# Operands of small VectorE operations moved from SBUF to PSUM: the last batch's reciprocal root and the threshold of a search

## The chip, the cores and the metric

The kernel runs on one core of a Trainium2 chip. A core has five engines that matter here: TensorE (PE, with its weight loads PEld), VectorE (DVE), ScalarE (ACT), GpSimd (POOL) and SyncE (SP), which issues most DMAs. SBUF is the working memory of 128 partitions, and PSUM is the memory of 8 banks that TensorE writes. The metric is the device time of one execution in microseconds (us), as the median of several runs. Lower is better.

## The reference

One transformer layer over 8 batches of 512 tokens with 128 features: attention, a layer norm, a mixture of experts, a layer norm. Cut to what matters here:

```
x = _layernorm(x + attention(x))                     # 16 heads of 8, rope, causal softmax
scores = softmax(xf @ gate_weight.T).T               # 8 experts x 4096 tokens
vals, idx = top_k(scores.reshape(-1), 2 * 4096)      # the 8192 largest of all 32768 scores
gate = zeros.at[expert, token].add(vals)
out = sum_e gate[e] * (gelu(xf @ W1[e] + b1[e]) @ W2[e] + b2[e])
shared = gelu(xf @ Ws1 + bs1) @ Ws2 + bs2
x = _layernorm(x + out + shared)

def _layernorm(x, eps=1e-05):
    return (x - mean(x)) / sqrt(var(x) + eps)
```

## The kernel before, in words

Every engine has its own program, written out by hand in the order in which it runs, and the engines meet at semaphores. The order is fixed by the loops in the source: no scheduler decides anything. There are two parts. `attention` walks over the batches. `experts` then does the shared expert, the search for the top 8192 scores, and the experts.

The change lies at the seam of the two, in the first 70 us of `experts`. Two things run there side by side.

**The shared expert**, in a loop over t = 0 to 7 (512 tokens each). For each t, TensorE does four groups of three matmuls (`up`, L1257; f = 0 to 3) into PSUM banks 0 to 3; ScalarE applies gelu twice to each bank (L1138 to `h`, L1141 to `hh`, which is `h` rounded); GpSimd subtracts the two (`hl = h - hh`, L1092, a two-input operation on SBUF of 512 elements in each partition); and one step later TensorE does the twelve matmuls of `shared_down(t - 1)` (L1239) from `hh` and `hl` into bank 4. ScalarE copies bank 4 out (L1130).

**The last batch's attention tail**, which the attention loop did for the other batches but which for batch 7 is put between the steps of the shared expert (`tail[...]`). VectorE adds the residual (`res`, L312), takes the moments (L318, L323), and then computes 1/sqrt(var + eps) for 4 columns per partition. It has no root of its own: it makes a guess from the bits of the number (`rstd_guess`, L130 to L135) and improves it three times (`rstd_step`, L142, L144, L146). These are 13 operations of 4 elements per partition on the SBUF tile `nw`. Each but one is followed by `dve.drain()`, which lets no later VectorE operation start before the earlier one has written. Then four operations write the normalised `xn` (L335, 128 elements each, no drain between them). TensorE transposes `xn` in `pe_x1` (L249). That stands in TensorE's order after `shared_down(0)` and ahead of everything of t = 2, so TensorE waits there until `xn` is done. ScalarE copies the transposed block (L268, L269), TensorE makes the logits (L255), ScalarE takes the exponential (L273, for which it loads another table and then loads the gelu table again), and VectorE makes the scores (L342 to L353).

**The search** finds the bits of the 8192nd largest score, two bits in each of 15 rounds, from t = 2 on, three rounds for each t. `count_round` (L1384) builds four trial thresholds from the one found so far (`thr`, one number in each partition) and the round's bit patterns (`steps`), both in SBUF, and counts the scores at or over three of them (L1388). TensorE adds the counts over the partitions (`total`, L1210, into bank 7, columns 0 to 3). `end_round` compares with 8192 (L1394) and takes the largest trial that holds (L1396), which is written to `thr`. In TensorE's order `total` stands after f = 1 and after f = 3 of the `up` groups and after `shared_down`, so TensorE waits there for VectorE's counts if they are late:

```
                    if f in (1, 3) and (r := round_at(t, f // 2)) is not None:
                        total(r)
...
                if t > 0:
                    shared_down(t - 1)
...
                if (r := round_at(t, 2)) is not None:
                    total(r)
```

After round 15 `count_ties` and `select` mark the chosen scores, and the expert part starts from them.

Of the kernel before, what the change touches and what calls it, by code (L numbers as in the profile page):

```python
# [13 lines left out]
ALU = mybir.AluOpType  # L14
ACT = mybir.ActivationFunctionType
AX = mybir.AxisListType
# [3 lines left out]
U32 = mybir.dt.uint32  # L20
I32 = mybir.dt.int32

P = 128
# [6 lines left out]
NC = S // P  # L30
# [7 lines left out]
EPS = 1e-5  # L38
# [59 lines left out]
ROUNDS = 15  # L98
TRIES = 4
# [27 lines left out]
def rstd_guess(nc, dve, var, work):  # L127

    v, h, y, minus_half = (work[:, k, :] for k in range(4))
    nc.vector.tensor_scalar(v, var, EPS, None, ALU.add)  # L130
    dve.drain()
    nc.vector.tensor_scalar(h.bitcast(U32), v.bitcast(U32), 1, None, ALU.logical_shift_right)
    nc.vector.tensor_scalar(minus_half, v, -0.5, None, ALU.mult)
    dve.drain()
    nc.vector.tensor_scalar(y.bitcast(I32), h.bitcast(I32), -1.0, float(0x5F3759DF), ALU.mult, ALU.add)  # L135
    dve.drain()


def rstd_step(nc, dve, work):

    _, h, y, minus_half = (work[:, k, :] for k in range(4))
    nc.vector.tensor_tensor(h, y, y, ALU.mult)  # L142
    dve.drain()
    nc.vector.tensor_tensor(h, h, minus_half, ALU.mult)  # L144
    dve.drain()
    nc.vector.scalar_tensor_tensor(y, h, 1.5, y, ALU.add, ALU.mult)  # L146
    dve.drain()


def moe_layer(nc, xT, xr, early, late, w1, w2, table, out):  # L150
# [62 lines left out]
def tail_stages(nc, kept):  # L213
# [104 lines left out]
            nc.vector.bn_stats(bst[:, c, :], res[:, c, :])  # L318
        dve.drain()

    def dve_guess(dve):
        for c in range(NC):
            nc.vector.bn_aggr(bag[:, c, :], bst[:, c, :])  # L323
        dve.drain()
        rstd_guess(nc, dve, bag[:, :, 1], nw)

    def dve_to_pool():
# [565 lines left out]
def experts(nc, kept):  # L893
# [10 lines left out]
    with ctx:  # L904
        def sb(name, shape, dt=F32):
            return ctx.enter_context(nc.sbuf_tensor(name, shape, dt))

        def sem(name):
            return ctx.enter_context(nc.semaphore(name))

        tab = sb("tab", [P, sum(w for _, w in TABLE)])
        (iota, below, prior, own, own_prior, fulls, tile, minus_w, slot, spare, expert, rest, chunk) = (
            tab[:, sum(w for _, w in TABLE[:k]):sum(w for _, w in TABLE[:k + 1])] for k in range(len(TABLE)))
        ones = sb("ones", [P, P])
        before = sb("before", [P, P])
# [5 lines left out]
        thr, need = sb("thr", [P, 1]), sb("need", [P, 1])  # L921
        trial, cand, count = (sb(n, [P, TRIES]) for n in ("trial", "cand", "count"))
# [22 lines left out]
        h = sb("h", [P, NF, S])  # L945
# [45 lines left out]
        def round_at(t, place):  # L991

            r = 3 * (t - SEARCH) + place - 1
            return r if t >= SEARCH and 0 <= r <= ROUNDS else None
# [7 lines left out]
        JOBS = len(ORDER)  # L1002
        width = [S if d is not None else W for d, _ in ORDER]
        job_of = [i for i, (d, _) in enumerate(ORDER) if d is None]

        def tile_at(i):
# [372 lines left out]
        @block.vector  # L1379
        def _(dve):  # L1380
            flat = score[:].rearrange("p c e -> p (c e)")

            def count_round(r):
                nc.vector.tensor_tensor(trial[:].bitcast(U32), thr[:].bitcast(U32).to_broadcast([P, TRIES]),  # L1384
                                        steps[:, r, :].bitcast(U32), ALU.bitwise_or)
                dve.drain()
                for k in range(1, TRIES):
                    last = nc.vector.tensor_scalar(hit[:, k - 1, :], flat, trial[:, k:k + 1], 0.0, ALU.is_ge, ALU.add,  # L1388
                                                   accum_out=count[:, k:k + 1])
                last.then_inc(counted, 1)  # L1390

            def end_round(r):
                dve.wait_ge(totalled, r + 1)
                nc.vector.scalar_tensor_tensor(cand[:], pe_ps[:, 7, 0:TRIES], float(TOPK), trial[:], ALU.is_ge, ALU.mult)  # L1394
                dve.drain()
                nc.vector.tensor_reduce(thr[:], cand[:], AX.X, ALU.max)  # L1396
                dve.drain()

            def count_ties():
# [24 lines left out]
            def search(r):  # L1424

                if r is None:
                    return
                if r == ROUNDS:
                    select()
                    return  # L1430
                end_round(r)
                if r + 1 < ROUNDS:
                    count_round(r + 1)
                else:
                    count_ties()
# [3 lines left out]
            for t in range(NT):  # L1439
                if t == 0:  # L1440
                    for c in range(NC):
                        tail["dve_values"](dve, LAST, c, 4 + c)
                if t == SEARCH:
                    tail["dve_logits"](dve, LAST, 6)
                    tail["dve_scores"](dve, LAST)
                    count_round(0)
                search(round_at(t - 1, 2))
                for place in range(2):
                    search(round_at(t, place))
                    if (t, place) == (0, 1):  # L1450
                        tail["dve_residual"](dve, LAST, 6)
                        tail["dve_sums"](dve)
                        tail["dve_guess"](dve)
                        for _ in range(3):
                            rstd_step(nc, dve, kept["nw"])
                        tail["dve_norm"](dve, LAST, kept["nw"][:, 2, :])


# [170 lines left out]
            for part in range(2):  # L1629
                some = slice(HALF * part, HALF * (part + 1))  # L1630
                for b in range(4 * part, 4 * part + 4):
                    dve.wait_ge(fin_in[b], 16)
                    cols = slice(NC * b, NC * (b + 1))
                    nc.vector.tensor_tensor(fin[:, cols, :], fin[:, cols, :], back[:, cols, :].bitcast(F32), ALU.add)
                    dve.drain()
                    for c in range(NC * b, NC * (b + 1)):
                        nc.vector.bn_stats(bst2[:, c, :], fin[:, c, :])  # L1637
                dve.drain()
                for c in range(HALF * part, HALF * (part + 1)):
                    nc.vector.bn_aggr(bag2[:, c, :], bst2[:, c, :])  # L1640
                dve.drain()
                rstd_guess(nc, dve, bag2[:, some, 1], nw2[:, :, some])
                for _ in range(3):
                    rstd_step(nc, dve, nw2[:, :, some])
                nc.vector.scalar_tensor_tensor(shift2[:, some], bag2[:, some, 0], -1.0, nw2[:, 2, some], ALU.mult, ALU.mult)\
                  .then_inc(fin_stat, 1)
                dve.drain()
# [71 lines left out]
```

## Time and profile before

| what | us |
|---|---|
| median of 3 runs | 828.19 |
| lowest and highest of them | 827.25, 833.21 |
| the profiled execution, its own time | 832.39 |
| its span from the first to the last instruction | 830.7 |
| TensorE busy | 716.2 |
| VectorE busy | 576.8 |
| ScalarE busy | 526.4 |
| GpSimd busy | 447.1 |
| part of it that this case is about | about 466 to 530 |

The profiled execution is one more execution, with its own time; 1.7 us of it lie outside the span. The profile gives the start and length of every instruction on every engine, what ended an engine's idle time before it ("<-" and the releaser), and the clock that TensorE was granted. An instruction of VectorE that waits for something inside the engine's own data path, and not for a semaphore, is not shown as idle time: its row is simply longer than that of the same instruction elsewhere. So the same line is to be compared at several places.

### The profile page before, as it was taken

How to read it: one execution, taken by the hardware profiler on the slowest of the kernel's cores; microseconds unless marked ns; L12 is line 12 of the kernel's file. 1: busy time of each engine (PE TensorE's matmuls, PEld its weight loads, DVE VectorE, ACT ScalarE, POOL GpSimd, SP SyncE). 2: the span in 40 equal slices, each digit the busy share in tenths (PEclk: the TensorE clock that was granted, in tenths of full speed). 3: DMA queues.
4: the chain of work that ended last, by engine and by line, in shares of the span. 5: the costliest groups of instructions: out<-in, count | busy, mean ns of one | idle time of the engine just before them, and what ended most of it. 6: DMA issues, size and time to landing. Idle time of an engine off the chain costs nothing. (4 is left out here: it accounts for less than half of the span.)

```text
span 830.7 us, 16216 instructions
## 1 busy us (share of the span) xinstructions
PE 716.2 (86%) x4873; PEld 519.9 (63%) x4873; DVE 576.8 (69%) x1605; ACT 526.4 (63%) x1078; POOL 447.1 (54%) x646
## 2 busy tenths in 40 slices
PE   4799999999999999989997678889999799799910
PEld 1566665665656656656564455688888688688810
DVE  2767777776777776767763656658877587687656
ACT  1267757666667566666767565528878587778804
POOL 5255546644656456555545755431776577667520
PEclk8689999999999999999999979999999999999975
DMA  3412224215232142332410900081756476657243
GB/s 100 101 33 52 59 51 122 66 36 137 51 120 52 31 127 58 80 82 51 110 33 15 290 15 1 1 325 26 207 157 187 130 190 187 186 139 193 23 115 101
DMA packets 52903, 83.88 MB, mean 101 GB/s; under 512 B 10560, under 2 KB 35008, under 8 KB 47840
## 3 DMA queue, kind: packets, MB, share of 16 engines
q1 hardware_dynamic: 42624, 75.17, 30.9%
q0 software_dynamic: 10208, 7.85, 6.2%
q8 instruction: 34, 0.56, 0.3%
q14 instruction: 37, 0.30, 0.1%
HBM read 51.51 MB, written 18.90 MB: 85 GB/s over the span
## 5 line engine op out<-in xcount | busy, mean ns | idle before, releaser
L603 ACT ACTIVATE pexp<-ps 128x512 f32<-128x512 f32 (+1 forms) x384 | 194.3, 529 | 131.9 <-PE ps L704 128.2
L822 DVE TENSOR_REDUCE rmax<-ps 128x2 f32<-128x256 f32 (+3 forms) x256 | 207.7, 820 | 86.3 <-PE ps L691 82.4
L580 POOL TENSOR_SCALAR_AFFINE_SELECT pexp<-pexp 128x256 f32<-128x256 f32 x256 | 98.3, 408 | 173.2 <-ACT pexp L603 170.0
L704 PE MATMUL ps<-qk,km 128*128 128x512 f32 (+3 forms) x512 | 176.5, 390 | 1.7 <-ACT pexp L603 1.5
L687 PE MATMUL ps<-km,qk 128*128 128x128 f32 (+3 forms) x512 | 134.0, 344 | 9.3 <-DVE rmax L822 4.6
L704 PEld LDWEIGHTS ps<-qk,km 128*128 128x128 f32 x512 | 88.7, 191 | 78.0 <-ACT pexp L603 61.5
L1113 POOL DMA_INDIRECT accd<-early_sb,idx x58 | 94.6, 1632 | 62.7 <-DVE early_sb L1574 35.1
L1564 DVE TENSOR_TENSOR hl<-h,hh 128x256 fp32r<-128x256 f32 (+1 forms) x180 | 90.5, 518 | 34.4 <-ACT hh L1192 31.9
L687 PEld LDWEIGHTS ps<-km,qk 128*128 128x128 f32 x512 | 88.4, 195 | 23.2 <-DVE rmax L822 8.8
L718 PE MATMUL ps<-pexp,vaug 128*32 128x512 f32 (+3 forms) x1024 | 94.8, 444 | 3.0 <-POOL pexp L580 3.0
L1103 POOL DMA_INDIRECT xg<-xd,idx x58 | 59.4, 1023 | 46.4 <-DVE idx L1539 30.6
L691 PE MATMUL ps<-maskb,idb 128*128 128x128 bf16 x512 | 74.9, 229 | 0.0
L1092 POOL TENSOR_TENSOR hl<-h,hh 128x512 fp32r<-128x512 f32 x32 | 40.3, 1290 | 24.8 <-ACT hh L1141 24.8
L691 PEld LDWEIGHTS ps<-maskb,idb 128*128 128x128 bf16 x512 | 30.3, 101 | 32.3 <-issue 29.1
L619 ACT ACTIVATE km<-qk,late_sb 128x512 fp32r<-128x512 f32 x64 | 45.6, 717 | 7.6 <-DMA qk<-den 7.5
L761 PE MATMUL ps<-xq,early_sb 128*128 128x512 f32 x64 | 38.7, 699 | 9.1 <-DMA xq<-xT 8.1
L1186 ACT ACTIVATE h<-ps,dense_w 128x512 f32<-128x512 f32 x64 | 42.9, 703 | 3.5 <-PE ps L1330 3.5
L1345 PE MATMUL ps<-hh,dense_w 128*128 128x512 f32 x128 | 41.4, 404 | 0.0
L1330 PE MATMUL ps<-x1h,dense_w 128*128 128x512 f32 x128 | 41.2, 403 | 0.0
L537 POOL TENSOR_TENSOR km<-qk,late_sb 128x512 fp32r<-128x512 f32 x32 | 35.7, 1117 | 0.9 <-DMA qk<-den 0.9
L1186 ACT ACTIVATE h<-ps,w_more 128x256 f32<-128x256 f32 x60 | 29.0, 484 | 11.1 <-PE ps L1330 11.1
L853 DVE TENSOR_TENSOR rot<-ps,early_sb 128x512 f32<-128x512 f32 x32 | 22.0, 689 | 20.0 <-PE ps L761 18.2
(225 smaller groups left out, 1543.8 us busy)
## 6 DMA issues: line engine op xcount, KB each, us to landing
w_more<-wd SPq DMA_DIRECT2D x15, 1026.5 KB, 5.5
w_own<-wd SPq DMA_DIRECT2D x14, 1026.5 KB, 6.0
qk<-den SPq DMA_DIRECT2D x96, 128.0 KB, 2.4
wd<-w_own SPq DMA_DIRECT2D x8, 1024.0 KB, 6.3
w_stage<-w SPq DMA_DIRECT2D x18, 256.0 KB, 6.2
dense_w<-wd SPq DMA_DIRECT2D x2, 1026.5 KB, 6.4
xq<-xT SPq DMA_DIRECT2D x8, 256.0 KB, 3.3
xv<-xT SPq DMA_DIRECT2D x8, 256.0 KB, 2.9
```

The lines of the kernel that those rows point to most:

```text
L580: nc.gpsimd.affine_select(out=blk, in_=blk, compare_op=ALU.is_ge, fill=0.0, base=0, pattern=[[0, 2], [1, P]], channel_multiplier=-1).then_ ...
L603: nc.scalar.activation(pexp[:, g % 2, u, first:first + width], ps[:, 3 + k, 0:width], ACT.Exp, scale=SCALE).then_inc(b_exp, 1)
L619: nc.scalar.activation(km[:, g, j, :], qk[:, NG + g % 2, :].bitcast(F32), ACT.Copy, scale=heads[:, j:j + 1]).then_inc(km_act, 1)
L687: nc.tensor.matmul(ps[:, bank, at:at + width], qk[:, g, P * i:P * (i + 1)], km[:, g, 2 * jp + j, 0:width], start=(at == 0), stop=False, sk ...
L691: last = nc.tensor.matmul(ps[:, bank, at + P * i:at + width], idb[:], maskb[:], start=False, stop=True, skip_group_check=True)
L704: last = nc.tensor.matmul(ps[:, 3 + k, at:at + S - P * i], km[:, g, u, P * i:P * (i + 1)], qk[:, g, P * i:S], start=(at == 0), stop=True, ...
L718: last = nc.tensor.matmul(ps[32 * j:32 * j + 32, 6, P * i:S], vaug[:, i, 4 * g + j, :], pexp[:, g % 2, j, SEG[i]:SEG[i] + S - P * i], star ...
L822: nc.vector.tensor_reduce(rmax[:, g % 2, i, 2 * jp:2 * jp + 2], scores, AX.X, ALU.max).then_inc(a_max, 1)
L1103: nc.gpsimd.indirect_dma_start(out=xg[:, q % AHEAD, k, :], out_offset=None, in_=xd, in_offset=bass.IndirectOffsetOnAxis(ap=idx[:, q, k:k + ...
L1113: nc.gpsimd.indirect_dma_start(out=accd, out_offset=bass.IndirectOffsetOnAxis(ap=idx[:, q, k:k + 1], axis=0), in_=yg[:, q % 2, k, :], in_o ...
L1186: last = nc.scalar.activation(h[:, f, 0:n], pe_ps[:, f, 0:n], ACT.Gelu_apprx_tanh, bias=bias)
L1564: nc.vector.tensor_tensor(hl[:, i % 2, f, 0:n], h[:, f, 0:n], hh[:, i % 2, f, 0:n].bitcast(F32), ALU.subtract).then_inc(hl2, 1)
```

## The change

No instruction is added, taken away or moved: the order of every engine is as before, and VectorE issues the same operations on as many elements. What changes is where small operands live.

- `rstd_apart` takes the place of `rstd_guess` and three times `rstd_step` for the last batch (t = 0 of the shared expert). The value, its shifted bits and the running estimate `y` are in `near`, which is columns 0 to 11 of PSUM bank 5. The constant factor `minus_half` and the scratch `work` are in `far`, the old SBUF tile `nw`. The step is reordered so that each operation has at most one input in SBUF: `work = y * minus_half`, `work = y * work`, `y = (work + 1.5) * y`. The last result goes to SBUF, where L335 (L358 in the new file) reads it as before.
- The search's threshold lives in column 8 of PSUM bank 7 from round 1 on. Round 0 still reads `thr` in SBUF, and the last round writes `thr` in SBUF for `count_ties`.

The other seven batches, whose root is improved by GpSimd, and the final layer norm keep `rstd_guess` and `rstd_step`.

```
+def rstd_apart(nc, dve, var, near, far, result):
+
+    v, h, y = (near[:, k, :] for k in range(3))
+    minus_half, work = (far[:, k, :] for k in range(2))
+    nc.vector.tensor_scalar(v, var, EPS, None, ALU.add)
+    dve.drain()
+    nc.vector.tensor_scalar(h.bitcast(U32), v.bitcast(U32), 1, None, ALU.logical_shift_right)
+    nc.vector.tensor_scalar(minus_half, v, -0.5, None, ALU.mult)
+    dve.drain()
+    nc.vector.tensor_scalar(y.bitcast(I32), h.bitcast(I32), -1.0, float(0x5F3759DF), ALU.mult, ALU.add)
+    dve.drain()
+    for k in range(3):
+        nc.vector.tensor_tensor(work, y, minus_half, ALU.mult)
+        dve.drain()
+        nc.vector.tensor_tensor(work, y, work, ALU.mult)
+        dve.drain()
+        nc.vector.scalar_tensor_tensor(y if k < 2 else result, work, 1.5, y, ALU.add, ALU.mult)
+        dve.drain()
...
+            near = pe_ps[:, 5, 0:3 * NC].rearrange("p (k c) -> p k c", k=3)
+            thr_near = pe_ps[:, 7, 2 * TRIES:2 * TRIES + 1]
 
             def count_round(r):
-                nc.vector.tensor_tensor(trial[:].bitcast(U32), thr[:].bitcast(U32).to_broadcast([P, TRIES]),
+                found = thr[:] if r == 0 else thr_near
+                nc.vector.tensor_tensor(trial[:].bitcast(U32), found.bitcast(U32).to_broadcast([P, TRIES]),
                                         steps[:, r, :].bitcast(U32), ALU.bitwise_or)
...
-                nc.vector.tensor_reduce(thr[:], cand[:], AX.X, ALU.max)
+                nc.vector.tensor_reduce(thr_near if r + 1 < ROUNDS else thr[:], cand[:], AX.X, ALU.max)
...
-                        tail["dve_guess"](dve)
-                        for _ in range(3):
-                            rstd_step(nc, dve, kept["nw"])
+                        tail["dve_moments"](dve)
+                        rstd_apart(nc, dve, kept["bag"][:, :, 1], near, kept["nw"], kept["nw"][:, 2, :])
                         tail["dve_norm"](dve, LAST, kept["nw"][:, 2, :])
```

`dve_moments` is the first half of the old `dve_guess` (L323 and its drain) under a name of its own.

## Rows read from the trace of the kernel before

**Rows 1.** Waits, 460 to 560 us: who for whom, us in total, times, longest.

```profile
PEld ps L1210 <- DVE hit L1388: 12.9, 10, 2.2
...
PE ps L1210 <- DVE hit L1388: 8.6, 10, 1.7
...
PE ps L249 <- DVE xn L335: 6.1, 1, 6.1
```

**Rows 2.** Timeline of VectorE, the root and `xn`: start, us, engine, line, operation.

```profile
468.72 0.92 DVE L130 TENSOR_SCALAR nw<-bag 128x4 f32<-128x4 f32 x1
469.71 1.17 DVE L132 TENSOR_SCALAR nw<-nw 128x4 uint32<-128x4 uint32 x1
470.80 0.16 DVE L133 TENSOR_SCALAR nw<-nw 128x4 f32<-128x4 f32 x1
...
472.22 1.16 DVE L142 TENSOR_TENSOR nw<-nw 128x4 f32<-128x4 f32 x1
...
477.11 0.16 DVE L144 TENSOR_TENSOR nw<-nw 128x4 f32<-128x4 f32 x1
...
478.37 1.12 DVE L335 TENSOR_SCALAR xn<-res,bag,nw 128x128 f32<-128x128 f32 x4
```

**Rows 3.** Timeline of GpSimd: eight operations in one row, then the fourth of them.

```profile
467.07 9.94 POOL L1092 TENSOR_TENSOR hl<-h,hh 128x512 fp32r<-128x512 f32 x8
...
470.82 1.30 POOL L1092 TENSOR_TENSOR hl<-h,hh 128x512 fp32r<-128x512 f32 x1
```

**Rows 4.** Timeline of VectorE and GpSimd at batch 6's `xn`, in the attention loop.

```profile
449.57 0.41 POOL L580 TENSOR_SCALAR_AFFINE_SELECT pexp<-pexp 128x256 f32<-128x256 f32 x1
...
449.62 0.44 DVE L335 TENSOR_SCALAR xn<-res,bag,nwp 128x128 f32<-128x128 f32 x1
```

**Rows 5.** Groups of VectorE by line, 485 to 530 us: busy us, mean ns.

```profile
L1384 DVE TENSOR_TENSOR trial<-thr,steps 128x4 uint32<-128x4 uint32 x15 | 6.7, 447 | 1.5 <-issue 0.4
L1388 DVE DVE_READ_ACCUMULATOR hit<-score,trial 128x1 f32 x45 | 3.7, 83 | 0.0
L1394 DVE SCALAR_TENSOR_TENSOR cand<-ps,trial 128x4 f32<-128x4 f32 x15 | 2.4, 161 | 8.7 <-PE ps L1210 8.7
```

**Rows 6.** Timeline of TensorE and ScalarE around the last `xn` and around batch 6's.

```profile
450.46 0.63 PE L249 MATMUL ps<-late_sb,xn 128*128 128x128 f32 x4 [2.35 <-DVE xn L335]
452.75 1.03 PE L255 MATMUL ps<-late_sb,x1T 128*128 128x8 f32 x8
...
479.54 1.12 PE L249 MATMUL ps<-late_sb,xn 128*128 128x128 f32 x4 [6.07 <-DVE xn L335]
...
481.83 1.87 PE L255 MATMUL ps<-late_sb,x1T 128*128 128x8 f32 x8
...
481.98 0.69 ACT L1138 ACTIVATE h<-ps,late_sb 128x512 f32<-128x512 f32 x1 [0.20 <-PE ps L1257]
```

**Rows 7.** Windows: us, busy by engine PE, PEld, DVE, ACT, POOL, then PEclk, DMA share, GB/s.

```profile
479.50:487.00 7.50, 7.46 (x23) 6.07 (x24) 2.23 (x11) 6.05 (x9) 1.28 (x1) 0.50 0.14 37
...
541.00:545.00 4.00, 1.74 (x16) 1.60 (x15) 3.75 (x24) 0.92 (x2) 0.00 (x0) 1.00 0.86 339
545.00:548.60 3.60, 3.60 (x20) 3.60 (x20) 2.67 (x11) 0.00 (x0) 0.01 (x1) 0.53 0.92 358
```

**Rows 8.** Timeline of VectorE, three trials of the search.

```profile
488.17 0.57 DVE L1384 TENSOR_TENSOR trial<-thr,steps 128x4 uint32<-128x4 uint32 x1
...
497.80 1.25 DVE L1384 TENSOR_TENSOR trial<-thr,steps 128x4 uint32<-128x4 uint32 x1
...
506.74 0.45 DVE L1384 TENSOR_TENSOR trial<-thr,steps 128x4 uint32<-128x4 uint32 x1
```

**Rows 9.** Timeline of TensorE, four of the search's totals; in brackets its idle time ahead.

```profile
496.91 0.39 PE L1210 MATMUL ps<-count,ones 128*128 128x4 f32 x2 [1.08 <-DVE hit L1388]
...
500.49 0.39 PE L1210 MATMUL ps<-count,ones 128*128 128x4 f32 x2 [0.29 <-DVE hit L1388]
...
505.85 0.39 PE L1210 MATMUL ps<-count,ones 128*128 128x4 f32 x2 [0.65 <-DVE hit L1388]
...
508.98 0.28 PE L1210 MATMUL ps<-count,ones 128*128 128x4 f32 x2
```

More of the change, by code:

```diff
@@ L319, in dve_sums, with dve_moments @@
         dve.drain()
-    def dve_guess(dve):
+    def dve_moments(dve):
         for c in range(NC):
@@ L324, in dve_guess @@
         dve.drain()
+    def dve_guess(dve):
+        dve_moments(dve)
         rstd_guess(nc, dve, bag[:, :, 1], nw)
```

## The prediction

> **What bounds the kernel now.** I read the waits of the stretch first, then VectorE's timeline, then GpSimd's beside it, then TensorE's. The waits show that TensorE stands still for VectorE at two places: once, for 6.1 us, ahead of the transposes of `xn`, and ten times, for 8.6 us together, ahead of a total of the search [rows 1]. So in this stretch VectorE's small chains set the end, and not its throughput.
>
> The timeline of VectorE says why the first chain is long. The same kind of 4-element operation takes 0.16 us at one place and 1.16 us at another [rows 2]. L130, L132, L135, the first L142, L144 and L146 and the second L142 are long (seven operations, 0.92 to 1.17 us); everything behind 477.1 us is 0.16 us. GpSimd's timeline shows what ended there: eight `hl` subtractions without a gap from 467.07 to 477.01 us [rows 3]. The fourth runs from 470.82 to 472.12, and each long VectorE row ends within 0.05 us of the end of a GpSimd row: L132 at 470.88, L142 at 473.38. So a small VectorE operation waits for the GpSimd operation under way, is let in when that one ends, and its drained successor meets the next one. What doesn't wait is as telling. L1394 has one input in PSUM and one in SBUF, writes SBUF, and takes 161 ns in the mean of 15, although GpSimd is busy in much of that stretch; L1384, with two inputs in SBUF, takes 447 ns in the mean [rows 5]. L133, sent right behind L132 without a drain, took 0.16 us [rows 2].
>
> **The change, term 1: the root.** L130 starts at 468.72 and L335 at 478.37, so the chain takes 9.65 us [rows 2]. Undisturbed, an operation with its drain costs 0.24 us (0.16 us and 0.08 us of drain, the step behind L144). With one operation of the 13 undrained and 0.3 us ahead of L335, which waits on semaphores too, the chain is 11 x 0.24 + 0.08 + 0.3 = 3.0 us. In the new form no operation of it has two SBUF inputs, and none reads and writes SBUF alone. L335 would start at 468.72 + 3.0 = 471.7 instead of 478.37, 6.65 us earlier.
>
> This I don't credit in full, because L335 isn't changed and now comes into GpSimd's busy time. Batch 6 shows how it fares there: an L335 that starts just behind a GpSimd operation takes 0.44 us and ends 0.08 us after it (450.06 against 449.98), and it was sent with no drain ahead of it [rows 4]. So four L335 alternate with GpSimd. The first waits for the fourth `hl`, which ends at 472.12; each of the other three waits for one more, at 9.94 / 8 = 1.24 us each [rows 3]. The last L335 ends at 472.12 + 3 x 1.24 + 0.08, about 475.9. Before, it ended at 478.37 + 1.12 = 479.49. **Term 1 is 3.6 us.** Nothing hides it: TensorE waits 6.07 us for exactly this row [rows 6], and 2.5 us of that wait stay.
>
> The Trainium skill speaks against the full 6.65 us as well. Its page "SBUF — State Buffer", section "Who interferes with whom", says that VectorE and GpSimd share one pair of ports as an exclusive lock, taken by a VectorE operation with two SBUF inputs or in a two-port mode, and `tensor_scalar` from SBUF to SBUF has that mode. By that rule L335 is caught as I have it, and the trace agrees: 0.44 us where it meets GpSimd.
>
> **Term 2: TensorE's clock.** Behind the wait of 6.07 us TensorE runs at a granted clock of 0.50, the 1.2 GHz level, until 487 us [rows 7]. The transposes take 1.12 us there and 0.63 at batch 6 (behind a wait of 2.35 us, at full clock), the logits 1.87 and 1.03 [rows 6]. If the shorter wait leaves the clock at 2.4 GHz, ScalarE's part comes 0.49 us earlier by the transposes and 0.20 by its own wait for L1257 [rows 6], together 0.7, and the first total another 0.1, as it no longer queues behind slow matmuls. The logits' gain is covered by ScalarE, which has two gelus and a table load ahead of the exponential. So the term lies between 0 and 0.8 us. The trace has both outcomes: no fall behind 2.35 us of idling at batch 6, and a fall to 0.53 in a stretch that follows one with 1.74 us of work in 4.00 [rows 7]. **I take 0.4 us.**
>
> **Term 3: the search.** The 15 L1384 take 6.7 us and would take 15 x 0.16 = 2.4 without waits, so 4.3 us go [rows 5]. Not all of it is on the path. Where `shared_down` stands between two totals, TensorE has more work than VectorE: 508.98 - 505.85 = 3.13 us, with no wait of TensorE [rows 9]. That hides the excess at 488.17 (0.57 - 0.16 = 0.41) and at 506.74 (0.29) [rows 8]. At 497.80 the excess is 1.09, and the interval over which it falls is 500.49 - 496.91 = 3.58, so only 3.58 - 3.13 = 0.45 counts and 0.64 is hidden. Hidden together: 1.34. **Term 3 is 4.3 - 1.3 = 3.0 us.** What is late next there is VectorE still: its three counts and the way through TensorE and back stay, and 9 of the 14 intervals between totals stay bound by VectorE.
>
> **The unknown price: PSUM as a small operand.** Reading costs nothing by the trace: L1394 with a PSUM input is at 161 ns, L144 with SBUF inputs at 0.16 us [rows 2, 5]. No row shows VectorE writing PSUM. I bound one operation by -0.08 us (the shortest VectorE row is 83 ns, so half of 0.16 is all that can go [rows 5]) and by +0.12 us (the four undisturbed L335, with 128 elements and two scalars, come to 1.12 / 4 = 0.28 us each, the nearest longer kind [rows 2]). I take 0, since L1394 is the nearest row. At +0.12 on 12 operations the chain ends 1.4 us later, L335 starts at 473.1, and the four end at 477.1: term 1 is 2.4. The search has two such operations in each of 9 rounds, 2.2 us: term 3 is 0.8. With half of term 2 that leaves 3.4 us, 824.8 us. At -0.08 L335 could catch the operation before (1.2 us more) and the search gains 1.4: 9.6 us.
>
> **Sum.** 3.6 + 0.4 + 3.0 = 7.0 us. The profiled execution would go from 832.39 to 825.4 us. Its time is 4.2 us above the median of the runs shown; none of the terms depends on that difference, so I take the gain off the median: 828.19 - 7.0 = 821.2 us. GpSimd itself gains next to nothing, and it isn't waited for. All of it comes before the expert part starts, which begins from what the search found, and so shifts as a whole.
>
> **The rivals.**
>
> *The L335 don't alternate.* For it: L133 slipped in behind L132 [rows 2]. If the four go in together behind the fourth `hl`, they end at 473.0, and TensorE has hardly any wait; ScalarE is then the next one late, with the copy of bank 4 until 474.9, which takes 1.0 us back. Term 1 is 6.5 - 1.0 = 5.5, term 2 is 0.8, together with 3.0 it is 9.3 us: 818.9 us. Against it: batch 6 [rows 4], which has L335 itself.
>
> *PSUM operands cost a little, and L335 misses a slot.* L335 has 0.35 us to spare ahead of 472.1. An added 0.06 us on each of 12 operations, 0.7 us, uses that up; the four end one GpSimd operation later, at 477.1. Term 1 is 2.4, term 2 is 0.2, term 3 is 3.0 - 9 x 2 x 0.06 = 1.9: 4.5 us, 823.7 us. Against it are the 161 ns of L1394 [rows 5]; for it, that writing is untested.
>
> The Trainium skill has this rival: "VectorE: DVE Perf Modes", section "The TRN2 errata — SBUF-src ops pay a fixed extra latency per instruction", gives VectorE 120 fixed cycles from a PSUM source and 58 from SBUF, which at its 0.96 GHz is 65 ns more, as an estimate by that page. The trace doesn't agree for reads: 161 against about 160 ns.
>
> *The gain is taken up later.* The expert part waits for scatter DMAs, and a start 7 us earlier could end in a longer wait there. Nothing in the waits of 460 to 560 us is for a DMA on this path, and those DMAs are started by the work that shifts. Price: up to all of it, 828.2 us, with 826 as the middle.
>
> *Slower.* Each operation that writes PSUM and each that reads back what VectorE has just written there takes the long way. The four L335 can't end before 477.6 then, so term 1 is 1.9 us, and the search pays 18 such operations. It decides from (1.9 + 3.0) / 18 = 0.27 us per operation. At 0.4 us term 1 is 1.5 and the search is 7.2 - 3.0 = 4.2 us worse: 2.7 us slower, 830.9 us. That is a price of over twice the operation's own 0.16 us, and no row has one.
>
> *The change doesn't do what it says*: the small operations wait for GpSimd because they write SBUF. L1394 writes SBUF and doesn't wait [rows 5], so I give it no more than 0.02; it would give 828 us.
>
> **How the numbers follow.** Chances: forecast 0.58, no alternation 0.15, missed slot 0.14, taken up later 0.07, slower 0.04, no effect 0.02. The range should hold 8 in 10. It reaches down past the 818.9 of the first rival by the spread of the runs, to 817.0, and up past the missed slot to 826.8, where the far bound of the PSUM price (824.8) and the middle of the third rival still lie inside. One per cent is 8.3 us, about what a measurement of this kernel tells from no change. Faster by more: 0.13 of the first rival, and 0.17 of the forecast, whose 7.0 us is only 1.3 short of that while the runs before lie 6 us apart; 0.30. Slower by over 1% would need over 0.5 us per PSUM operation: 0.03. Within 1%: 0.67.
>
> **What would show it.** Right: the 13 operations of the root at 0.16 us each, about 3.0 us in all; the four L335 (L358 in the new file) together some 4 us long, each ending 0.08 us behind a GpSimd row; TensorE's wait ahead of L249's transposes 2.5 us; the trials at 0.16 us; 3.13 us between totals with `shared_down` between them and 2.4 to 2.5 elsewhere. Wrong: L335 rows of some 0.3 us inside GpSimd's eight (the first rival), 4-element rows of 0.22 us and more (the second or the fourth), a gap of 7 us at 530 us that is smaller at the end (the third).

## The result, and the profile after

The changed kernel took 826.84 us (median of 20 runs, 821.4 to 835.6) where the kernel before took 831.63 us in the same comparison (20 runs, 827.2 to 842.6). The ratio is 0.9939 (0.9916 to 0.9962): 5.1 us faster, at most 7.0 and at least 3.2. Forecast were 7.0 us and 821.2 us, with a range of 817.0 to 826.8. Some executions of every kernel are slower as a whole (over 1.5% above its fastest), and the ratios here and the pooled medians near the end leave them out, while the other medians are over all runs. A second comparison of the same two kernels, among the experiments, gave 0.9876 (0.9834 to 0.9918), 10 us. The profiled execution took 821.4 us, with a span of 819.5 us, where before's took 832.39 and 830.7. Of the 11 us between those two spans only some 6 to 7 are the change's, as the experiments show.

The waits of the same stretch, who for whom, us in total, times, longest (before: [rows 1]):

```profile
PEld ps L1233 <- DVE hit L1414: 9.8, 9, 1.4
...
PE ps L1233 <- DVE hit L1414: 5.9, 9, 1.0
...
PE ps L269 <- DVE xn L358: 2.5, 1, 2.5
```

TensorE's one wait for `xn` went from 6.1 to 2.5 us and its waits for the counts from 8.6 to 5.9 us. L269, L358, L1233 and L1414 are the old L249, L335, L1210 and L1388.

VectorE's timeline of the root and of `xn` in the changed kernel (start, us; before: [rows 2]):

```profile
468.09 0.17 DVE L154 TENSOR_SCALAR ps<-bag 128x4 f32<-128x4 f32 x1
468.33 0.17 DVE L156 TENSOR_SCALAR ps<-ps 128x4 uint32<-128x4 uint32 x1
...
470.79 0.16 DVE L166 SCALAR_TENSOR_TENSOR nw<-nw,ps 128x4 f32<-128x4 f32 x1
471.10 4.18 DVE L358 TENSOR_SCALAR xn<-res,bag,nw 128x128 f32<-128x128 f32 x4
...
471.50 1.33 DVE L358 TENSOR_SCALAR xn<-res,bag,nw 128x128 f32<-128x128 f32 x1
```

GpSimd beside it (before: [rows 3]):

```profile
466.44 9.99 POOL L1115 TENSOR_TENSOR hl<-h,hh 128x512 fp32r<-128x512 f32 x8
...
471.44 1.32 POOL L1115 TENSOR_TENSOR hl<-h,hh 128x512 fp32r<-128x512 f32 x1
```

The reader is to see two things. All small operations of the root run at 0.15 to 0.17 us in the middle of GpSimd's eight subtractions, and the chain from L154 to L358 is 3.0 us, where it was 9.65. And the unchanged four `xn` operations now take 4.18 us where they took 1.12: the second starts at 471.50 and ends at 472.83, 0.07 us behind the end of GpSimd's row at 472.76. From the first small operation to the last `xn` it is 7.2 us, before it was 10.8.

TensorE behind it (before: [rows 6]), and its clock over the next 6.8 us (a window: us, busy of PE, PEld, DVE, ACT, POOL, PEclk, DMA, GB/s; before: [rows 7]):

```profile
475.33 0.68 PE L269 MATMUL ps<-late_sb,xn 128*128 128x128 f32 x4 [2.49 <-DVE xn L358]
...
477.19 1.87 PE L275 MATMUL ps<-late_sb,x1T 128*128 128x8 f32 x8
```

```profile
475.80:482.60 6.80, 6.80 (x22) 5.19 (x20) 2.39 (x12) 6.30 (x9) 1.91 (x2) 0.50 0.17 43
```

The transposes ran fast (0.68 us) and the logits slow (1.87 us): from 475.33 to 475.80 the granted clock was 1.00, the 2.4 GHz level, and behind that 0.50, the 1.2 GHz level.

The groups of the search (busy us, mean ns; before: [rows 5]) and four totals (before: [rows 9]):

```profile
L1420 DVE SCALAR_TENSOR_TENSOR cand<-ps,trial 128x4 f32<-128x4 f32 x15 | 2.4, 162 | 9.9 <-PE ps L1233 9.9
L1422 DVE TENSOR_REDUCE ps<-cand 128x1 f32<-128x4 f32 x14 | 2.3, 166 | 1.0
L1410 DVE TENSOR_TENSOR trial<-ps,steps 128x4 uint32<-128x4 uint32 x14 | 2.3, 162 | 1.4 <-issue 0.4
```

```profile
504.59 0.39 PE L1233 MATMUL ps<-count,ones 128*128 128x4 f32 x2 [0.62 <-DVE hit L1414]
507.09 0.39 PE L1233 MATMUL ps<-count,ones 128*128 128x4 f32 x2 [0.61 <-DVE hit L1414]
510.21 0.28 PE L1233 MATMUL ps<-count,ones 128*128 128x4 f32 x2
512.60 0.39 PE L1233 MATMUL ps<-count,ones 128*128 128x4 f32 x2 [0.63 <-DVE hit L1414]
```

No trial waits any more: 162 ns in the mean, where it was 447. The intervals are 2.50, 3.12 and 2.39 us. Of the 3.12 TensorE waits for nothing; it does `shared_down` there.

### The profile page after: what moved, and what is told of

Its sections match the earlier page's. It is cut to its first block and busy times, and to the rows that moved or that the text cites. A ratio compares the mean times of both kernels' runs of the same rounds, so it can differ in the third digit from the quotient of the medians.

```text
span 819.5 us, 16216 instructions
## 1 busy us (share of the span) xinstructions
PE 715.6 (87%) x4873; PEld 519.9 (63%) x4873; DVE 568.8 (69%) x1605; ACT 526.3 (64%) x1078; POOL 448.3 (55%) x646
## 5 line engine op out<-in xcount | busy, mean ns | idle before, releaser
L710 PE MATMUL ps<-km,qk 128*128 128x128 f32 (+3 forms) x512 | 131.5, 339 | 10.2 <-DVE rmax L845 5.7
L741 PEld LDWEIGHTS ps<-pexp,vaug 128*32 128x32 f32 x1024 | 20.5, 108 | 22.1 <-POOL pexp L603 3.5
```

Source lines behind the costliest of these rows:

```text
L710: nc.tensor.matmul(ps[:, bank, at:at + width], qk[:, g, P * i:P * (i + 1)], km[:, g, 2 * jp + j, 0:width], start=(at == 0), stop=False, sk ...
L741: last = nc.tensor.matmul(ps[32 * j:32 * j + 32, 6, P * i:S], vaug[:, i, 4 * g + j, :], pexp[:, g % 2, j, SEG[i]:SEG[i] + S - P * i], star ...
```

## The experiments

To compare stretches I take differences of two starts in one profile, so that what comes earlier in an execution drops out:

- *stage* is from the last batch's first statistics row (L318) to TensorE's first `ranks` matmul (L1299), that is, all that the change touches;
- *root* is from the same start to the first total, *search* from the first to the 15th total;
- *ranks* is from the first `ranks` to the dense gates (L1608), and *mid* is from VectorE's 41st to its 81st `hl` row of the experts. Neither is touched by any kernel here.

The lines are those of the kernel before. Differences named in the text are taken before rounding.

| kernel | root | search | stage | ranks | mid | span |
|---|---|---|---|---|---|---|
| before | 20.1 | 40.8 | 77.4 | 16.8 | 55.8 | 830.7 |
| before, second profile | 20.2 | 39.8 | 76.7 | 18.4 | 52.5 | 834.5 |
| changed | 16.1 | 37.8 | 70.5 | 18.4 | 49.4 | 819.5 |
| changed, second profile | 16.2 | 37.8 | 70.5 | 18.4 | 49.2 | 821.2 |
| changed, third profile | 16.4 | 37.9 | 70.8 | 15.2 | 54.6 | 826.2 |
| root only | 16.6 | 40.0 | 73.1 | 18.4 | 55.4 | 832.3 |
| search only | 20.2 | 38.8 | 75.5 | 16.8 | 55.1 | 834.6 |
| counts twice | 17.0 | 55.6 | 89.3 | 15.2 | 49.3 | 835.9 |
| two SBUF guess operations | 18.1 | 38.2 | 72.9 | 16.8 | 49.6 | 824.8 |
| xn in halves | 18.5 | 37.9 | 72.9 | 16.8 | 56.5 | 822.3 |
| residual in PSUM | 13.7 | 37.9 | 68.2 | 15.2 | 52.7 | 817.8 |
| the same, ScalarE swapped | 13.7 | 37.9 | 68.2 | 15.2 | 52.0 | 819.4 |
| the same, totals spread | 13.7 | 35.2 | 66.2 | 15.2 | 54.4 | 825.9 |

**One part at a time, and the whole again.** The question was whether the two parts add up, and whether what they gain by the end of the search reaches the end of the kernel. Root only:

```
-                found = thr[:] if r == 0 else thr_near
+                found = thr[:]
...
-                nc.vector.tensor_reduce(thr_near if r + 1 < ROUNDS else thr[:], cand[:], AX.X, ALU.max)
+                nc.vector.tensor_reduce(thr[:], cand[:], AX.X, ALU.max)
```

> Only the root of the last batch is changed; the search's threshold stays in SBUF. Stage: the last xn ends 7.2 us behind the first small operation of the root (10.8 before), the first total 3.9 us earlier than before measured from there, and the trials of the search are long again (about 6.7 us for 15). Theory A (what is gained by 530 us is carried whole to the end): 3.9 us faster than before, ratio 0.9953. Theory B (about a third is given back behind the search, so that the measured 0.9939 is what 6.9 us become): 2.7 us, 0.9967.

Measured: ratio 0.9888 (0.9842 to 0.9934), 9 us, where theory A had 3.9 and theory B 2.7, so the interval holds neither. The stage is 3.5 to 4.3 us shorter than the two of before. The first total came 3.4 to 3.6 us earlier (3.9 expected). Search only:

```
-                        tail["dve_moments"](dve)
-                        rstd_apart(nc, dve, kept["bag"][:, :, 1], near, kept["nw"], kept["nw"][:, 2, :])
+                        tail["dve_guess"](dve)
+                        for _ in range(3):
+                            rstd_step(nc, dve, kept["nw"])
```

> Only the search's threshold is in PSUM; the root is as before. Stage: 15 trials of 0.16 us, 3.0 us gained between the first and the last total. Theory A: 3.0 us, ratio 0.9964. Theory B: 2.1 us, 0.9975.

Measured: 0.9959 (0.9922 to 0.9996), which holds both theories, and a stage 1.1 to 1.9 us shorter. Between the first and the 15th total it gained 1.1 to 2.0 us, where 3.0 were expected. The changed kernel again, with no edit:

> The changed kernel unchanged, on the same chip and against the same runs of before as the others. Stage gain 6.9 us. Theory A: ratio 0.9917. Theory B: 0.994, and in its profile the stretch between the search and the first expert job is longer than before's (the clock falls for longer there).

Measured: 0.9876 (0.9834 to 0.9918), and the same stage to 0.1 us. The interval just holds theory A's 0.9917 and not theory B's 0.994, where the first comparison had 0.9939. *ranks* was longer than in the first profile of before, as theory B said; the last experiment takes that up. So one comparison here can be off by 5 us, and the end-to-end ratios can't separate the parts. The stage can.

My expectation of the trials in root only was wrong. The 15 took 4.1 us and not 6.7: their waits depend on where GpSimd's rows fall, and that moves. The same holds for the kernel before, in its second profile (a group of the search, busy us, mean ns):

```profile
L1384 DVE TENSOR_TENSOR trial<-thr,steps 128x4 uint32<-128x4 uint32 x15 | 4.1, 272 | 1.5 <-issue 0.4
```

So term 3 of the forecast is 2.0 to 3.0 us, and not 3.0.

The two profiles of before differ in the first interval between totals too, over which `shared_down` runs and TensorE is busy throughout. What goes with its length is the granted clock in it: 3.05 us at a mean of 1.00 (before) and 3.03 at 1.00 (changed), but 3.89 at 0.76 (before, second profile), 3.98 at 0.74 (root only) and 3.94 at 0.75 (search only). Of the 2.0 us by which the changed kernel's search is shorter than that of before's second profile, 0.9 lie in this interval and only 1.2 in the 13 others.

**More work in place of less.** To measure how much of a shift reaches the end, a larger one helps. Each round's counts are made twice:

```
+                for k in range(1, TRIES):
+                    nc.vector.tensor_scalar(hit[:, k - 1, :], flat, trial[:, k:k + 1], 0.0, ALU.is_ge, ALU.add,
+                                            accum_out=count[:, k:k + 1])
+                dve.drain()
                 for k in range(1, TRIES):
```

> The changed kernel with each round's three counts made twice (same values, a drain between the sets): 15 x 1.4 us more on VectorE. Stage: 9 intervals between totals that VectorE bounds grow by 1.4 us, and 5 that TensorE bounds grow from 3.13 to 3.8, and the first total is 1.4 later: 17 us longer by the end of the search. Theory A: 17 us slower end to end than the changed kernel, so 10 slower than before, ratio 1.012. Theory B (what moves the start of the expert part is taken up by a third): 11 us slower than the changed kernel, ratio 1.008 or less.

Measured: 1.0144 (1.0097 to 1.0192) against before. In the same comparison its median was 844.4 us and the changed kernel's 823.6: 20.8 us for a stage 18.8 us longer (89.3 - 70.5). Theory B, which had a third of it taken up, expected 11. By this largest shift, what the stage gains or loses reaches the end. The size was expected at 17 us: only two of the intervals became longer than VectorE's round (4.55 and 4.60 us), where five were to be TensorE's at 3.8. Two of its totals:

```profile
487.56 0.39 PE L1233 MATMUL ps<-count,ones 128*128 128x4 f32 x2 [0.59 <-DVE hit L1418]
491.43 0.39 PE L1233 MATMUL ps<-count,ones 128*128 128x4 f32 x2 [1.99 <-DVE hit L1418]
```

The round is 3.87 us where it was 2.4 to 2.5.

**Which operations wait.** In the changed kernel, the value and its shifted bits go back to SBUF, so two operations read one SBUF tile and write one:

```
-    v, h, y = (near[:, k, :] for k in range(3))
-    minus_half, work = (far[:, k, :] for k in range(2))
+    y = near[:, 2, :]
+    minus_half, work, v, h = (far[:, k, :] for k in range(4))
```

> The changed kernel with the value and its shifted bits in SBUF again: two operations of the root then read one SBUF tile and write one, and none reads two. Theory (one SBUF input with an SBUF output is enough to wait): those two rows 0.9 to 1.2 us, the rest 0.16, and the last xn ends 8.7 us behind the first operation (7.2 in the changed kernel). Rival (only two SBUF inputs wait): all 0.16, 7.2 us.

Its timeline of VectorE:

```profile
470.87 0.93 DVE L154 TENSOR_SCALAR nw<-bag 128x4 f32<-128x4 f32 x1
471.88 1.17 DVE L156 TENSOR_SCALAR nw<-nw 128x4 uint32<-128x4 uint32 x1
472.96 0.16 DVE L157 TENSOR_SCALAR nw<-nw 128x4 f32<-128x4 f32 x1
473.19 0.17 DVE L159 TENSOR_SCALAR ps<-nw 128x4 int32<-128x4 int32 x1
```

The first two wait; L159, which reads SBUF but writes PSUM, doesn't, although a GpSimd subtraction runs from 472.98 to 474.27. The last `xn` ends 8.6 us behind L154 (8.7 expected; the rival said 7.2). So "at most one input in SBUF", as the change is described, tells half: a one-input `tensor_scalar` from SBUF to SBUF waits too, as L130, L132 and L135 did in the kernel before. The Trainium skill's page "SBUF — State Buffer", section "Who interferes with whom", names both classes: an operation with two SBUF inputs, and one in a two-port mode, which a `tensor_scalar` can enter. The traces agree with both: L142, with two SBUF inputs, took 1.16 us in the kernel before [rows 2], L156, with one, 1.17 us here.

**How the four xn alternate.** Each is cut into two of 64 elements:

```
-            last = nc.vector.tensor_scalar(xn[:, c, :], res[:, c, :], bag[:, c, 0:1], rstd[:, c:c + 1],
-                                           ALU.subtract, ALU.mult)
+            for k in range(halves):
+                some = slice(D * k // halves, D * (k + 1) // halves)
+                last = nc.vector.tensor_scalar(xn[:, c, some], res[:, c, some], bag[:, c, 0:1], rstd[:, c:c + 1],
+                                               ALU.subtract, ALU.mult)
```

> The changed kernel with each of the four xn operations cut into two of 64 elements. Theory (one operation is let in for each GpSimd operation, however short it is): the fifth waits too, the eight take 6.0 us from the first start to the last end, 4.2 in the changed kernel. Rival (what is let in is an amount of data, or a short one slips in behind its predecessor as L133 did): 4.2 us or less.

VectorE's timeline, all eight, then the first, the second, the fifth and the sixth:

```profile
467.26 6.01 DVE L360 TENSOR_SCALAR xn<-res,bag,nw 128x64 f32<-128x64 f32 x8
...
467.26 0.43 DVE L360 TENSOR_SCALAR xn<-res,bag,nw 128x64 f32<-128x64 f32 x1
467.61 1.33 DVE L360 TENSOR_SCALAR xn<-res,bag,nw 128x64 f32<-128x64 f32 x1
471.30 1.30 DVE L360 TENSOR_SCALAR xn<-res,bag,nw 128x64 f32<-128x64 f32 x1
472.52 0.30 DVE L360 TENSOR_SCALAR xn<-res,bag,nw 128x64 f32<-128x64 f32 x1
```

6.0 us, as the theory had it. Half the data waits as long as the whole: VectorE is let in once for each GpSimd operation, and the rows become short when GpSimd's eight are done. A 4-element operation sent without a drain behind one that has just waited is the exception: L133 in the kernel before and L157 in the experiment before this one took 0.16 us, SBUF to SBUF. Why, no run here shows.

**Take that wait away too.** The last batch's residual stays in PSUM bank 6, so `xn` reads no SBUF tile but its scalars:

```
...
+        nc.vector.tensor_tensor(ps[:, bank, :], ps[:, bank, :], xres[:].rearrange("p c d -> p (c d)"), ALU.add).then_inc(r_done, 1)
...
+        rows = res if bank is None else ps[:, bank, :].rearrange("p (c d) -> p c d", c=NC)
...
-            last = nc.vector.tensor_scalar(xn[:, c, :], res[:, c, :], bag[:, c, 0:1], rstd[:, c:c + 1],
+            last = nc.vector.tensor_scalar(xn[:, c, :], rows[:, c, :], bag[:, c, 0:1], rstd[:, c:c + 1],
```

> The changed kernel, and the last batch's residual stays in PSUM bank 6 too, so that the four operations that write xn read no SBUF tile but their scalars. Theory (the four xn rows are long only because an SBUF-to-SBUF one-input operation meets GpSimd as well): each of them 0.40 us, the four end 1.5 us behind the first one's start (4.2 in the changed kernel), TensorE's wait ahead of the transposes is gone, and ScalarE's copy of bank 4 is next. First total 2.0 to 2.4 us earlier than in the changed kernel, measured from the last batch's first statistics row. Rival (any VectorE operation that writes 128 elements of SBUF waits for GpSimd): xn rows of 1.3 us, no gain.

Timelines of VectorE, TensorE and ScalarE:

```profile
466.97 1.37 DVE L366 TENSOR_SCALAR xn<-ps,bag,nw 128x128 f32<-128x128 f32 x4
...
468.52 0.60 PE L269 MATMUL ps<-late_sb,xn 128*128 128x128 f32 x4
...
471.08 0.61 PE L275 MATMUL ps<-late_sb,x1T 128*128 128x8 f32 x4 [1.26 <-ACT x1h L289]
...
472.20 1.28 ACT L293 ACT_TABLE_LOAD   x1
```

`xn` takes 1.37 us, TensorE waits for nothing ahead of the transposes, and the first total is 2.4 us earlier. Reading 128 elements from PSUM wasn't free: the same four operations took 1.12 us from SBUF where GpSimd was idle [rows 2], 0.06 us less each. End to end 0.9889 (0.9809 to 0.9969), from 4 runs. Then ScalarE's copy of bank 4 was put behind the transposed block's:

```
+                if t == 1:
+                    tail["act_x1"](act, LAST, 7)
                 if t > 0:
                     shared_output(t - 1)
-                if t == 1:
-                    tail["act_x1"](act, LAST, 7)
```

> As the one before, and ScalarE copies the transposed block ahead of bank 4's copy at t = 1. The first total another 0.4 to 0.6 us earlier. End to end about 2.8 us faster than the changed kernel, 9.5 faster than before, ratio 0.9886.

Nothing came of it: 13.7 us to the first total in both, and the ratio of 0.9937 (0.9898 to 0.9977) leaves out the 0.9886 expected. ScalarE reaches its table load (L293 above) after the same work in either order, and the exponential, and so the search, waits for that load and not for the logits. TensorE's clock didn't matter there either: it stayed at 1.00 from the transposes to the first total in the swapped kernel and fell to 0.50 in the other. I had followed the logits and forgotten the engine's own order.

**What is left of the search's bound.** On top of that, TensorE makes its totals at evener places:

```
-                    if f in (1, 3) and (r := round_at(t, f // 2)) is not None:
-                        total(r)
...
+                    if f == 2 and (r := round_at(t, 0)) is not None:
+                        total(r)
...
+                def between():
+                    if (r := round_at(t, 1)) is not None:
+                        total(r)
...
-                    shared_down(t - 1)
+                    shared_down(t - 1, between)
```

where `shared_down` calls `between` behind its sixth matmul.

> The kernel with the residual in PSUM and ScalarE's copies swapped, and TensorE makes its three totals for each t at other places: after three of the four up groups, after half of shared_down, and after the whole of it, where it was after two, after four and after shared_down. TensorE then has 2.1, 2.1 and 1.4 us of work between totals in place of 1.4, 3.1 and 1.4, all under VectorE's 2.4. Theory (VectorE's round of 2.4 to 2.5 us is the only bound left): 14 intervals of 2.4 to 2.5, 34.3 us from the first to the 15th total (37.8 in the changed kernel), so 3.5 us gained by the end of the search. Rival (the four gelu pairs, the four GpSimd subtractions or the wait for hl become late and give back 1 to 3 us): intervals of 3 us at the half of shared_down. End to end by the theory 0.984 to 0.988 against before.

Three totals:

```profile
485.08 0.36 PE L1241 MATMUL ps<-count,ones 128*128 128x4 f32 x2 [1.10 <-DVE hit L1428]
487.54 0.39 PE L1241 MATMUL ps<-count,ones 128*128 128x4 f32 x2 [0.60 <-DVE hit L1428]
490.04 0.39 PE L1241 MATMUL ps<-count,ones 128*128 128x4 f32 x2
```

Every interval is now 2.5 us (one 2.85), none 3.1, and from the first to the 15th total it is 35.2 us, 2.7 less than in the kernel it builds on. The theory said 34.3: I had taken 2.4 for some intervals that are 2.5, and one has 0.4 us more. The rival's late intervals didn't appear. Of the 2.7 us the stage keeps 2.0, as the total behind the 15th now has TensorE's work ahead of it. The median was 819.7 us against 833.2 for before, ratio 0.9834 (0.9778 to 0.9890). Its median is the lowest of all versions. Against the changed kernel it is the stage, 66.2 and 70.5 us, that shows the gain; the ratios overlap.

**Chance or the kernel's own?** Two stretches that no kernel touches differ between the first profiles of before and after: *ranks* by 1.6 us against the change and *mid* by 6.4 us for it. Each kernel was profiled again, unchanged.

> The kernel before, unchanged, for a second profile. If the length of the low clock behind the search (3.4 us before, 6.8 in both profiles of the changed kernel) belongs to the kernel, it is 3.4 again and the stretch from the first ranks to the dense gates 16.8 us. If it is chance it may be 15.2 or 18.4 us. The stretch of the experts where TensorE waited 5.3 us at once: 55.8 us again if it belongs to the kernel, 49 to 53 if chance.

> The changed kernel for a third profile. If the longer low clock belongs to it: 18.4 us from the first ranks to the dense gates and 49.3 us in the stretch of the experts, as in its other two profiles. If chance: another of 15.2, 16.8 and 18.4.

Windows over *ranks* in before's second profile, in the changed kernel's first, and in its third:

```profile
545.76:564.19 18.43, 18.43 (x124) 17.97 (x125) 7.98 (x34) 5.20 (x9) 7.28 (x7) 0.81 0.72 287
```

```profile
537.17:555.61 18.44, 18.44 (x124) 17.97 (x125) 7.98 (x34) 5.21 (x9) 7.29 (x7) 0.81 0.73 288
```

```profile
540.75:555.93 15.18, 15.18 (x124) 14.71 (x125) 8.19 (x34) 5.20 (x9) 7.17 (x7) 1.00 0.87 348
```

The same 124 matmuls take 18.4 us at a mean granted clock of 0.81 and 15.2 at 1.00, in either kernel. *mid* was 52.5 us in before's second profile and 54.6 in the changed kernel's third, so it is chance as well: over all 13 profiles it lies between 49.2 and 56.5, in no order of kernels. In the profile where it was 55.8, VectorE waited once 6.5 us for a scatter DMA, and TensorE then 5.3 us for VectorE. That is why 11 us between two spans was no measure of the change.

## Why the prediction was off

*Term 1, the root: right.* Forecast was a last `xn` 3.6 us earlier behind L130. Measured: 10.77 against 7.19 us, 3.6. The step that carried it was not to credit the full 6.65 us, because the unchanged `xn` operations would run into GpSimd's busy time. They did, each ended 0.07 to 0.09 us behind a GpSimd row, and TensorE's wait was 2.49 us where the text had 2.5. The halves agree with one operation for each GpSimd operation, and the residual in PSUM shows that nothing else held them.

*Term 2, the clock: right in size, by a way between the two I gave.* 0.4 us was taken; between the first profiles the first total came 3.95 us earlier, 0.4 over term 1 (0.1 to 0.6 over all pairs of profiles). The clock didn't stay up, it fell a little later: the transposes were fast, which is the 0.4 us, but the logits were slow and ScalarE's wait of 0.20 us for the old L1257 stayed. That the middle of the two outcomes came true was in part luck.

*Term 3, the search: mis-sized.* 3.0 us in the two profiles I could compare first, 2.0 us against the second profile of before, and 0.9 of these 2.0 lie in the first interval, where that profile has the lower clock. The step that failed is reading the waits of 15 trials from one execution: the 15 rows take 6.7 us in one and 4.1 in another, as they depend on how GpSimd's rows fall against VectorE's. The working over the intervals held, 2.39 to 2.50 us where VectorE bounds and 3.12 to 3.14 where TensorE does, except for the first interval where the clock is low, and for one of 2.74 (2.83 in before's first profile) that has 0.4 us of issue time in both kernels. The stage as a whole gained 5.8 to 6.9 us, the differences of two profiles of before and three of after. I had 7.0.

*The price of PSUM operands: right.* The trial reads PSUM at 162 ns where the same operation takes 0.16 us from SBUF undisturbed. The one write with a row for both places, the threshold, takes 166 ns into PSUM and 156 into SBUF (the last round's). The missed slot would have needed 0.06 us for each operation of the root, and didn't happen. Neither did the slow case. In the chain, L157 reads PSUM and writes SBUF in 0.15 us, and the old L133 took 0.16 from SBUF to SBUF [rows 2]. The Trainium skill's page "VectorE: DVE Perf Modes", section "The TRN2 errata — SBUF-src ops pay a fixed extra latency per instruction", gives 65 ns more from PSUM, as an estimate by its cycles. These rows don't agree with it.

*Taken up later: no.* The doubled counts brought 20.8 us end to end for 18.8 us of stage. The smaller shifts can't show it: root only came out at 9 us for a stage 3.5 to 4.3 us shorter, the residual with ScalarE swapped at 5 us for 8.5 to 9.2.

*The step that put the time out of its range: the level.* The text took the gain off "the median of the runs shown", 828.19 us, from three runs. In the comparison itself before's median was 831.63 us, 3.4 higher. The other 2.2 us of the miss (826.84 against 821.2) are gain: 4.8 us between the medians for a forecast of 7.0. Either part alone would have left the time inside the range; the two together put it 0.04 us above. Over the four comparisons that have their own runs of before the pooled median is 831.7 us (58 runs), and over its two comparisons the changed kernel's is 825.9 us (24 runs): 5.8 us less, the lower end of the stage's gain. The range's upper end, 826.8, was built on the low level and the rivals' prices, with nothing in it for the median of three runs being 3.4 us low, though the profiled execution's 832.39 us stood beside it. The expert part alone spreads by several us from one execution to the next (*mid* by 7.3, *ranks* by 3.3).

*What stays open.* Why the first comparison gave 5.1 us and the second 10 is put down to that spread, but not shown: the changed kernel's stage is the same to 0.1 us in its profiles from the two, and before wasn't profiled in the second. Which DMA makes *mid* long in one execution and not in the next wasn't tried. Root only and search only together shorten the stage by 4.6 to 6.2 us and the whole change by 5.8 to 6.9. In both single kernels the first interval between totals was 3.9 to 4.0 us and not 3.0, at a mean clock of 0.74 and 0.75, as in before's second profile. In these three the granted clock rises 1.9 to 2.1 us behind the first total, in the first profile of before and the three of the changed kernel 0.1 to 0.9 us ahead of it. Why isn't known.

## What to carry to other kernels

Where a VectorE row is several times as long as its like elsewhere (here 1.16 and 0.16 us) and ends with a GpSimd row, suspect that it waits for GpSimd's SBUF access. Moving one operand into PSUM freed it here, at no price for operations of 4 elements. When such a chain is shortened, look at what stands behind it: the next SBUF-to-SBUF operations can move into GpSimd's busy time and wait in its place, so move them too. With a kernel whose executions spread by 1%, take the level from many runs and the gain from a stretch between two rows of the same trace.

## What the runs showed of the hardware

- VectorE got in once for each GpSimd operation: 128 and 64 elements both waited a whole `hl` subtraction (1.30 to 1.33 us). A 4-element operation sent without a drain behind one that had just waited took 0.16 us.
- GpSimd lost little by all this: eight subtractions took 9.94 us with the seven long rows of the root among them and 9.99 with the four of `xn`, and four took 5.03 us later in the changed kernel, where no trial waits.
- A one-input operation from SBUF to SBUF waited, from SBUF to PSUM it didn't (1.17 and 0.17 us in the same chain).
- A PSUM source cost nothing that shows at 4 elements (0.15 to 0.17 us) and 0.06 us at 128 elements.
- TensorE's clock can fall just after it has resumed from a wait: behind a wait of 2.49 us the transposes were at full speed and the next 6.8 us at 0.50.
